# Feed-forward stage of a fused layer: barrier removed, scales spread by TensorE, second layer begun twelve steps into the next group

### What is the reference?

```python
xp = x @ W_in + b_in                       # attention-like layer
ig, fg = sigmoid(xp @ W_ig + b_ig), sigmoid(xp @ W_fg + b_fg)
hs = scan(h = fg*h + ig*((xp @ W_B + b_B) @ B_mat))
y  = tanh(hs @ C_mat + xp @ W_D + b_D) @ W_out + b_out + xp
x  = layernorm(x + layernorm(y)*gamma + beta)
def act_quant(x):                          # per row
    scale = 127.0 / clip(max(abs(x), -1), 1e-5)
    return clip(round(x * scale), -128, 127) / scale
def weight_quant(w):                       # ternary, one scale
    scale = 1.0 / clip(mean(abs(w)), 1e-5)
    return clip(round(w * scale), -1, 1) / scale
h   = act_quant(x) @ weight_quant(w1).T    # 1024 -> 4096
h   = silu(depthwise_conv3(h) + conv_b)    # along the sequence
out = layernorm(x + act_quant(h) @ weight_quant(w2).T)
```

### What was edited?

The barrier goes. Buffers of the feed-forward stage are put by hand where buffers of the attention lie that are free early, so weights of the first layer and the first rows load during the last attention group, and each engine waits only for what it touches. The ladder's last three tiles run beside the first 30 steps of the feed-forward. The scales are spread by three small matmuls per group against the identity (`pe_dq`, in step 10) and a ScalarE copy (`act_dq`, step 11), without DRAM. The second layer of a group begins at step 12 of the next group (`M2S = NP + 12`), four steps earlier than before, and the steps of quantization are 5, 6, 7, 9, 10, 11, 13, 14.

```diff
+DQP = 10
-QUANT_AT = {5: 0, 6: 1, 8: 2, 9: 3, 11: 4, 12: 5, 14: 6, 15: 7}
-NSTEP = NP * (NG + 2) + 3
+QUANT_AT = {5: 0, 6: 1, 7: 2, 9: 3, 10: 4, 11: 5, 13: 6, 14: 7}
+M2S = NP + 12
+NSTEP = M2S + NP * NG + 3
-LAST_SLOT = 24 * NAG + 30
+NSLOT = 24 * NAG
+LADDER_STEPS = 30
...
     def sp_stage_b(sp):
-        sp.wait_ge(r1_st, 16 * NT)
-        sp.wait_ge(r1q_st, 16 * (NT + 1))
-        sp.wait_ge(lad_v, LV * NT)
-        sp.wait_ge(lad_g, LG * NT)
-        sp.nop().then_inc(stage_done, 1)
...
     def sp_stage_c(sp):
-        sp.wait_ge(dq_mv, 1)
-        sp.dma_start(out=dq_hbm[:], in_=dqrow[:]).then_inc(dq_st, 16)
+        for i in range(4):
+            sp.wait_ge(tb_st[i], 16 * NU // 4)
+        wait_attention(sp, 0)
         for qd in range(4):
...
             if qd == 0:
-                sp_group_loads(sp, 0)
-        sp_group_loads(sp, 1)
+                wait_stream_done(sp)
+                sp_group_r1q(sp, 0)
+        sp_group_r1q(sp, 1)
...
+    def pe_dq(pe, g):
+        pe.wait_ge(lad_g, LG * (2 * g + 3))
+        if g >= 2:
+            pe.wait_ge(mx_v, 3 * (g - 2) + 1)
+        for t, c0, c1 in ((2 * g, 1, 128), (2 * g + 1, 0, 128), (2 * g + 2, 0, 3)):
+            o = (t - 2 * g) * 128 + c0 - 1
+            mm = pe.matmul(ps_t[:, o:o + c1 - c0],
+                           dqcols[:, t:t + 1].to_broadcast([128, 128]), s_idf[:, c0:c1],
+                           start=True, stop=True)
+        mm.then_inc(dq_mm, 1)
...
     def pe_stage_c(pe):
-        pe.wait_ge(stage_done, 1)
-        pe.transpose(ps_t[0:NT, 0:128], dqcols[:], s_idf[:]).then_inc(dq_tr, 1)
-        for i in range(NP * (NG + 2)):
+        pe.wait_ge(z_ev, 8 * NAG)
...
+        pe_dq(pe, 0)
+        for i in range(M2S + NP * NG):
             L, p = divmod(i, NP)
-            q, g2 = L - 1, L - 2
+            q, (g2, p2) = L - 1, divmod(i - M2S, NP)
+            if tile_piece(NSLOT + i, 0) is not None:
+                pe_transposes(pe, tile_piece(NSLOT + i, 0))
+            if i == M2S:
+                pe.wait_ge(lad_v, LV * (NT - 1) + 4)
             if g2 >= 0:
-                for j in range(8 * p, 8 * p + 8):
+                for j in range(8 * p2, 8 * p2 + 8):
                     pe_m2(pe, g2, j)
...
+            if p == DQP and L + 1 < NG:
+                pe_dq(pe, L + 1)
...
     def dve_stage_c(v):
-        v.wait_ge(stage_done, 1)
...
-            k = (i - 4) // 4 - 2 * NP // 4
+            k = (i - 4 - M2S) // 4
             if i % 4 == 0 and 0 <= k < 4 * NG:
                 dve_o_half(v, k // 2, k % 2)
+            if i < LADDER_STEPS:
+                dve_tile(v, NSLOT + i)
...
+    def act_dq(a, g):
+        a.wait_ge(dq_mm, g + 1)
+        if g >= 2:
+            a.wait_ge(h_ev, NP * (g - 1))
+        a.activation(dqs[g % 2][:], ps_t[:, 0:HW], AF.Copy).then_inc(dq_cp, 1)
...
     def act_stage_c(a):
-        a.wait_ge(stage_done, 1)
-        a.wait_ge(cw_v, 2)
...
-            tn = (i - 9) // 8 - 2 * NP // 8
-            if i % 8 == 1 and 0 <= tn < 2 * NG:
+            tn = (i - M2S - 9) // 8
+            if (i - M2S) % 8 == 1 and 0 <= tn < 2 * NG:
                 act_o_square(a, tn)
...
+            if p == DQP + 1 and L + 1 < NG:
+                act_dq(a, L + 1)
+            if i < LADDER_STEPS:
+                act_tile(a, NSLOT + i)
+            if i == LADDER_STEPS:
+                wait_ladder(a)
```

More of the change, by code:

```diff
@@ L168, in build_nc @@
     w2q_hbm = nc.dram_tensor("w2q_hbm", [DH, H], F8, kind="Internal").ap()
-    dq_hbm = nc.dram_tensor("dq_hbm", [NT, 128], F32, kind="Internal").ap()
     r1_hbm = nc.dram_tensor("r1_hbm", [EXT, H], F32, kind="Internal").ap()
@@ L175, in build_nc @@
     st_c = contextlib.ExitStack()
-    def sb(stack, name, shape, dt=F32):
-        return stack.enter_context(nc.sbuf_tensor(name, shape, dt))
     def psum(stack, name, shape):
@@ L184, in sem @@
         return root.enter_context(nc.semaphore(name))
[L187 to L236, removed]
+    SIZES = {"small": 3616, "win": 32768, "wdx": 32768 + 16640, "wout": 32768,
+             "stream": RS * 4 * SW, "tern": 8192, "mid": 23936, "z": 16640, "ladder": 24576}
@@ new lines, in build_nc, with at @@
+    start, fill = {}, {}
+    off = (nc.sbuf_base + 31) // 32 * 32
+    for reg, size in SIZES.items():
+        start[reg] = fill[reg] = off
+        off += size
+    def at(reg, name, shape, dt=F32):
+        size = 4 if dt == F32 else 1 if dt == F8 else 2
+        for n in shape[1:]:
+            size *= n
+        t = nc.alloc_sbuf_tensor_at(name, shape, dt, offset=fill[reg])
+        fill[reg] += (size + 31) // 32 * 32
+        assert fill[reg] <= start[reg] + SIZES[reg], (name, reg)
+        return t
@@ new lines, in build_nc @@
+    s_idf = at("small", "s_idf", [128, 128])
+    s_mean = at("small", "s_mean", [128, 2])
+    dqcols = at("small", "dqcols", [128, NT])
+    s_convw = at("small", "s_convw", [128, 3 * 32])
+    s_convb = at("small", "s_convb", [128, 32])
+    s_cw = at("small", "s_cw", [128, 3 * 32])
+    s_mhalf = at("small", "s_mhalf", [128, 1])
+    acol = [at("small", f"acol{i}", [128, 8]) for i in range(2)]
+    tcl = [at("small", f"tcl{i}", [128, 12]) for i in range(2)]
+    s_qmask = at("small", "s_qmask", [128, NT])
@@ new lines, in build_nc @@
+    s_qm127 = at("small", "s_qm127", [128, NT])
+    s_hsel = at("small", "s_hsel", [GM, 1])
+    s_ones = at("small", "s_ones", [128, 128])
+    s_binc = at("small", "s_binc", [128, 8])
+    s_boutc = at("small", "s_boutc", [128, 8])
+    tacc = at("small", "tacc", [128, 2 * NU])
+    tsum = at("small", "tsum", [128, 2])
+    trec = at("small", "trec", [128, 2])
+    hs0 = at("small", "hs0", [S, 1])
+    bG = at("small", "bG", [GM, 1])
+    bgate = at("small", "bgate", [GM, 1])
+    bbc = at("small", "bbc", [128, 8])
@@ new lines, in build_nc @@
+    bst = [at("small", f"bst{i}", [128, 12]) for i in range(2)]
+    mv = [at("small", f"mv{i}", [128, 2]) for i in range(2)]
+    lc = at("small", "lc", [128, 16])
+    W_hi, W_lo = [], []
+    for reg, n in (("win", "Win"), ("wdx", "WD"), ("wout", "Wout")):
+        W_hi.append(at(reg, n + "_hi", [128, 8 * H], BF16))
+        W_lo.append(at(reg, n + "_lo", [128, 8 * H], BF16))
+    X_hi = [at("wdx", f"X_hi{i}", [128, 8 * AWM], BF16) for i in range(2)]
+    X_lo = [at("wdx", f"X_lo{i}", [128, 8 * AWM], BF16) for i in range(2)]
@@ new lines, in build_nc @@
+    stream = [at("stream", f"stream{i}", [128, SW]) for i in range(RS)]
+    tk = [at("tern", f"tk{i}", [128, 1024], I16) for i in range(2)]
+    tb = [at("tern", f"tb{i}", [128, 1024], F8) for i in range(4)]
+    pB_h = at("mid", "pB_h", [128, 8 * AWM], BF16)
+    pB_l = at("mid", "pB_l", [128, 8 * AWM], BF16)
+    yf = [at("mid", f"yf{i}", [128, AWM]) for i in range(2)]
+    CA = at("mid", "CA", [81, H], BF16)
+    hsA = [at("mid", f"hsA{i}", [81, AWM], BF16) for i in range(2)]
+    gs = [at("mid", f"gs{i}", [GM, 2 * AWM]) for i in range(3)]
@@ new lines, in build_nc @@
+    WG_hi = at("mid", "WG_hi", [128, 8 * GM], BF16)
+    WG_lo = at("mid", "WG_lo", [128, 8 * GM], BF16)
+    bmt = at("mid", "bmt", [128, 8 * S])
+    wigt = at("mid", "wigt", [128, 8 * S])
+    wfgt = at("mid", "wfgt", [128, 8 * S])
+    zS = [at("z", f"zS{i}", [128, 8 * AWM]) for i in range(2)]
+    xtm = at("ladder", "xtm", [128, H])
+    t_s = at("ladder", "t_s", [128, H])
+    ab = at("ladder", "ab", [128, H])
+    q_i = at("ladder", "q_i", [128, H], I16)
+    q_b = at("ladder", "q_b", [128, H], BF16)
@@ L237, in build_nc @@
+    s_gamb = at("ladder", "s_gamb", [128, H])
+    s_betb = at("ladder", "s_betb", [128, H])
     ps_a = psum(st_b, "ps_a", [128, 2048])
@@ L240, in build_nc @@
     st_b.close()
[L243 to L261, removed]
+    for reg in SIZES:
+        if reg != "small":
+            fill[reg] = start[reg]
+    w1q = at("win", "w1q", [128, 8 * DH], F8)
+    w2q = at("wout", "w2q", [128, 32 * H], F8)
+    hact = at("wdx", "hact", [128, RING * GW])
+    r1qg = [at("stream", f"r1qg{i}", [128, 8 * RQW], BF16) for i in range(2)]
+    hpre = [at("stream", f"hpre{i}", [128, 2 * HW]) for i in range(2)]
+    sc_a = [at("stream", f"sc_a{i}", [128, 2 * GW]) for i in range(2)]
+    habs = [at("tern", f"habs{i}", [128, 2 * GW]) for i in range(2)]
+    rmax2 = at("tern", "rmax2", [128, 2 * GW])
+    rmax = at("tern", "rmax", [128, GW])
+    hq_b = [at("mid", "hq_b0", [128, 32 * GW], BF16), at("z", "hq_b1", [128, 32 * GW], BF16)]
+    hq_i = [at("mid", f"hq_i{i}", [128, 4 * GW], I16) for i in range(2)]
+    dqs = [at("mid", f"dqs{i}", [128, HW]) for i in range(2)]
+    o_t = [at("ladder", f"o_t{i}", [128, H]) for i in range(2)]
+    sq_t = at("ladder", "sq_t", [128, H], BF16)
     ps_m1 = [psum(st_c, f"ps_m1_{i}", [128, 1024]) for i in range(2)]
@@ L266, in build_nc @@
     st_c.close()
-    stage_done = sem("stage_done")
     c_early = sem("c_early")
@@ L316, in build_nc @@
     tb_st = [sem(f"tb_st{i}") for i in range(4)]
-    dq_tr = sem("dq_tr")
-    dq_mv = sem("dq_mv")
-    dq_st = sem("dq_st")
```

(154 more changed lines are left out.)

### What does the profiler show before the change?

One profiled execution on the slowest core, in us unless ns is written; L12 is line 12 of the kernel. 1 busy time (PEld: TensorE's weight loads), 2 busy tenths in 40 slices (PEclk: granted clock), 3 DMA queues, 4 the chain that ended last, 5 costly groups with the idle time before them and its releaser, 6 DMA issues.

```text
span 1292.6 us, 25870 instructions; the slowest of 8 cores (1284.2 to 1292.6 us)
## 1 busy us (share of the span) xinstructions
PE 1106.4 (86%) x8427; PEld 840.1 (65%) x8427; DVE 858.7 (66%) x1553; ACT 739.2 (57%) x1171; POOL 231.3 (18%) x392
## 2 busy tenths in 40 slices
PE   2986899999999999999950376889898989898977
PEld 0554688989888888888840254556565656565533
DVE  4126526363647777776545298989797979797940
ACT  4136547576544647473312186868686868686831
POOL 0014001111125445463222000000000000000111
PEclk9989899999999999999985698889898989898989
DMA  8457778878547878674110662000202020201012
GB/s 259 142 181 267 211 227 235 257 219 270 183 138 209 226 209 269 201 260 150 48 58 35 169 160 59 22 8 18 78 18 78 18 78 18 78 18 50 17 65 82
DMA packets 88126, 170.79 MB, mean 132 GB/s; under 512 B 33581, under 2 KB 51681, under 8 KB 87994
## 3 DMA queue, kind: packets, MB, share of 16 engines
q1 hardware_dynamic: 80354, 147.67, 39.0%
q10 hardware_dynamic: 7640, 21.47, 4.8%
HBM read 133.17 MB, written 29.65 MB: 126 GB/s over the span
## 4 chain that ended last, share of the span: by engine, by line
PE 53%; DVE 14%; issue 12%; ACT 10%; DMA 6%; POOL 2%; SPq 1%; DVEq 1%; ACTq 0%; POOLq 0%
PE ps_a L588 12%; PE ps_a L589 12%; PE ps_a L590 12%; PE ps_o L638 6%; PE ps_m L657 4%; DVE hpre L976 4%; ACT sc_a L1253 3%; ACT hq_b L1275 2%; DVE sc_a L957 2%; DMA o_t<-r_hbm 2%; DMA stream<-W_in 2%; DVE sc_a L965 1%; DVE hq_i L1003 1%; PE ps_tr L494 1%; ACT hact L1264 1%
## 5 line engine op out<-in xcount | busy, mean ns | idle before, releaser
L657 PE MATMUL ps_m<-r1qg,w1q 128*128 128x258 bf16 x2048 | 264.5, 286 | 38.0 <-DVE hpre L976 23.3
L657 PEld LDWEIGHTS ps_m<-r1qg,w1q 128*128 128x128 fp8e4 x2048 | 207.2, 102 | 98.0 <-issue 44.9
L638 PE MATMUL ps_o<-w2q,hq_b 128*128 128x512 fp8e4 x1024 | 243.1, 385 | 1.6 <-ACT hq_b L1275 1.6
L1253 ACT ACTIVATE sc_a<-hpre,s_convb,s_cw 128x256 f32<-128x256 f32 x256 | 138.8, 589 | 98.1 <-DVE hpre L976 97.6
L638 PEld LDWEIGHTS ps_o<-w2q,hq_b 128*128 128x128 bf16 x1024 | 101.9, 100 | 106.8 <-issue 10.0
L588 PE MATMUL ps_a<-X_hi,Win_hi 128*128 128x256 bf16 (+1 forms) x512 | 140.2, 274 | 23.3 <-DVE Win_lo L704 23.3
L588 PE MATMUL ps_a<-pB_h,WD_hi 128*128 128x256 bf16 (+1 forms) x512 | 141.4, 276 | 10.3 <-DVE WD_lo L704 10.3
L589 PE MATMUL ps_a<-pB_l,WD_hi 128*128 128x256 bf16 (+1 forms) x512 | 141.7, 277 | 0.0
L588 PE MATMUL ps_a<-X_hi,Wout_hi 128*128 128x256 bf16 (+1 forms) x512 | 139.3, 272 | 2.5 <-DVE Wout_lo L704 1.3
L590 PE MATMUL ps_a<-pB_h,WD_lo 128*128 128x256 bf16 (+1 forms) x512 | 141.2, 276 | 0.0
L589 PE MATMUL ps_a<-X_lo,Win_hi 128*128 128x256 bf16 (+1 forms) x512 | 140.6, 275 | 0.0
(11 more groups left out here) (142 smaller groups left out, 1923.7 us busy)
## 6 DMA issues: line engine op xcount, KB each, us to landing
stream<-w1t_f SPq DMA_DIRECT2D x64, 512.0 KB, 6.9
stream<-w2t_f SPq DMA_DIRECT2D x64, 512.0 KB, 5.5
stream<-xo_fm SPq DMA_DIRECT2D x16, 520.0 KB, 6.0
stream<-xq_fm SPq DMA_DIRECT2D x16, 520.0 KB, 4.8
xtm<-x_tm ACTq DMA_DIRECT2D x16, 512.0 KB
r_hbm<-ab ACTq DMA_DIRECT2D x16, 512.0 KB
o_t<-r_hbm SPq DMA_DIRECT2D x16, 512.0 KB, 3.9
out_tm<-o_t SPq DMA_DIRECT2D x16, 512.0 KB, 2.7
```

The lines of the kernel that those rows point to most:

```text
L638: mm = pe.matmul(ps_o[:, nh * 512:(nh + 1) * 512], hq_b[g % 2][:, c * GW + si * 128:c * GW + si * 128 + 128], w2q[:, c * H + nh * 512:c * ...
L657: mm = pe.matmul(ps_m1[n % 2][:, i * 512:i * 512 + HW], w1q[:, c * DH + m * 128:c * DH + m * 128 + 128], r1qg[L % 2][:, c * RQW + 1:c * RQ ...
L1253: a.activation(sc_a[n % 2][:, i * GW:(i + 1) * GW], hpre[n % 2][:, i * HW + 1:i * HW + 1 + GW], AF.Identity, bias=s_convb[:, m:m + 1], sca ...
```

### How fast was the old version?

| what | us |
|---|---|
| time, median of 3 runs (lowest, highest) | 1293.49 (1293.44, 1295.07) |
| the profiled execution's own time | 1294.44 |
| its span, slowest core (of cores 1284.2 to 1292.6) | 1292.6 |
| stretch 660 to 735: PE busy, DVE busy | 10.6, 29.4 |
| stretch 735 to 780 (first group): PE busy, DVE busy of 45 | 32.6, 42.5 |
| stretch 913 to 977 (64 us, 390 matmuls, one group): PE, DVE, ACT busy | 59.7, 57.4, 47.3 |
| starts of the first layer's matmuls in three steps running | 941.74, 945.24, 948.74 |
| eight matmuls of the second layer (one step) | 1.89 |
| one tile's ladder among the last three, in series | 14.65 |
| of it VectorE: 1.29 + 0.22 + 1.29 + 1.30 + 1.30 + 0.22 + 1.23, and the quantization 0.81 with a reciprocal | 7.9 |

### What was predicted before the run?

VectorE with its waits was taken to set a steady group's 64 us. The sum was 1293.5 - 50 (gains) + 52 (six groups) + 8 (first stall), about 1304 us; predicted 1303, range 1275 to 1322.

### Faster or slower?

The edit hardly moved the run time (-0.45%).

The changed kernel takes 1288.40 us (median of 5 runs, 1288.08 to 1289.04) against 1294.01 (5 runs): a ratio of 0.9955, 95% interval 0.994 to 0.9969. It is 5.6 us faster, although its first layer starts 66 us earlier. The profiled execution has a span of 1287.5 us, before 1292.6.

The account below looks back on a forecast made before the run.

Parts of the forecast that it names:

- the price of the steady groups: Steady feed-forward groups: 64 us each becomes 71 to 72, plus 2 to 3 for half clock; six cost 45 to 60.
- the start: Last attention eviction to first layer: feed-forward begins at about 665 instead of 730.5; 24 us return, net gain 42 us.
- the kind of the price: Step 15: second layer needs the eighth cast, from step 14's quantization; VectorE stalls 5 to 6 us per group.
- the relief in step 5: Per group, the DMA wait of 1.4 us before the maximum goes.
- the clock counted twice: Per group, TensorE returns at half clock after idling, adding 2 to 3 us beyond 71 to 72.
- six groups instead of five: Steady loop: the longer period was charged to six groups, 45 to 60 us together.
- The first stall: First wait of VectorE from the earlier second layer, charged apart from the six groups: 6 to 9 us, 8 summed.
- The shorter end: End of kernel: four second-layer steps move into the first groups' idle TensorE, saving 4 x 1.9 = 7.6 us.

### Why was the prediction wrong?

Forecast was 1303 us, slower, with a range of 1275 to 1322; the kernel takes 1288.4 against 1294.0. The time lies in the range, the direction was wrong. The main cause of the measured outcome is that the change has two halves that nearly cancel. The early start alone, with the second layer left sixteen steps behind, gains 47.0 us (1247.96 against 1294.94) and is the fastest kernel measured. Beginning the second layer at step 12 loses nearly all of it: 40.4 us between that kernel and the changed one, and 37.0 us when it is done alone on the kernel before (1331.93). What is left is 5.6 us. The step that failed is the price of the steady groups: the wait that causes it was foreseen, but it was put at 52 us and measured 34.5.

**Right: the start.** It was said that the first layer would begin at about 665 and that three tiles with 24 us of VectorE's time would come back in the first two groups, net 42. It began at 664.8. In the kernel with the early start alone, the stretch to the first quantization is 18.5 us longer than before and the next group 5.4: 23.9 us.

**Right: the kind of the price.** It was said that in step 15 the second layer waits for a cast made from the quantization in step 14, and holds up the first layer behind it. In the changed kernel VectorE waits 8.00 us there, eviction 14 to eviction 15 takes 10.9 us (said: 8 to 9, and 2 to 3 for the clock), and the five steps behind it run at TensorE's 3.5 us: 17.5 us in all. With the second layer left sixteen steps behind, no wait for a cast is left and a group takes 63.5 us instead of 71.7. With only the first layer of step 15 moved ahead of the second layer's matmuls, the changed kernel takes 1274.4 us instead of 1288.4.

**Wrong: the relief in step 5, and with it the clock counted twice.** A group was put at 64 us, with 5 to 6 more for the stall, 2.7 more for the steps behind it and 1.4 less for a load before the maximum: 71 to 72 was written, though these terms add to 70.3 to 71.3. Then 2 to 3 us were added for TensorE coming back at half clock. A group takes 71.7 in all, and 64.7 before (mean of five; 64.0 was read from one). From eviction to eviction, means of the same five periods, steps 5 to 15, with the stall and the half clock in them, take 7.9 us more (forecast 7 to 9), steps 15 to 4 take 2.3 more (2.7), and from step 4 to step 5, where the maximum is waited for, 3.2 us less (1.4). In the kernel before, that last stretch took 11.3 us in the group read for the forecast, where it takes 8.4 in the changed kernel (889.52 to 897.88):

```profile
910.86 0.69 DVE L976 SCALAR_TENSOR_TENSOR hpre<-ps_m,dqs 128x516 f32<-128x516 f32 x1
...
922.14 0.70 DVE L976 SCALAR_TENSOR_TENSOR hpre<-ps_m,dqs 128x516 f32<-128x516 f32 x1 [2.22 <-PE ps_m L657]
```

In these two groups TensorE's wait for the maximum fell from 4.70 to 3.02 us, and the four broadcasts and sixteen matmuls behind it, at half clock before (1.19 and 3.65 us), took 0.68 and 2.87. The forecast had left that half clock in step 5 and added another in step 15. So the new wait took over part of the old one's cost, and the price per group is 7.0 us, where 7.5 to 10 were used.

**Wrong: six groups instead of five.** The last group with a first layer also has a stall, but the stretch behind it was not TensorE's to lose: from the seventh quantization to the eighth it takes 59.6 us against 60.1. Before, TensorE waited there 7.15 us for the maximum, which VectorE had late because a load of `o_t` held it for 7.53 us; so the stall fell into a wait that was there already. The kernel before:

```profile
1234.94 0.75 DVE L1037 SCALAR_TENSOR_TENSOR o_t<-ps_o,acol,o_t 128x512 f32<-128x512 f32 x1 [7.53 <-DMA o_t<-r_hbm]
...
1236.83 1.19 PE L677 MATMUL ps_s<-s_idf,acol 128*128 128x128 f32 x4 [7.15 <-DVE acol L992]
```

And the changed kernel, where TensorE does not wait there:

```profile
1240.69 0.61 PE L724 MATMUL ps_s<-s_idf,acol 128*128 128x128 f32 x4
```

The price of the steady groups was forecast at 45 to 60 us, 52 in the sum, and is 5 x 7.0 - 0.5, about 34.5. These 17 us are the miss: 1303 less 17 is 1286 us.

**Small terms.** The first stall was put at 8 us, in the middle of 6 to 9; it is 11.3 (75.6 against 64.3 us in that group with and without the early second layer). The shorter end was put at 7.6 us and is 9.0. With these two, 1286 becomes 1288.

The forecast set a gain of 50 us against a price of 60, both right in kind; measured, the gain is 65.7 - 23.9 + 9.0 = 50.8 and the price 34.5 + 11.3 = 45.8. So an error of a quarter in the price decided the direction.

How much of the early start's 47 us is due to the scales through TensorE instead of DRAM, and how much to the loads beside the attention, was not tried, nor was a second layer begun at step 13, 14 or 15. Why the groups of the early start alone are 1.2 us shorter than before is open.

### What carries over to other kernels?

When a stage is moved closer to the one that feeds it, count from the last piece: its producer's step, the consumer's latency behind it, and what stands behind the waiting instruction in the same engine's program order. Four steps won at the end (9 us once) were paid with 7 us in every group, since the wait lies in the loop and the gain outside it. And when a new wait is added to a loop that has one, follow one whole period with both in it: here the second took over part of the first one's cost, clock included, and in the last group a wait in front of an existing wait cost nothing.

### What did the runs show of the hardware that was not expected?

The granted clock did not answer to a wait by its length alone. After waits of 3.02 and 2.99 us for the maximum, in the changed kernel and in the one with step 15's first layer moved ahead of the second layer, the four broadcast matmuls behind them took 0.68 us in both; but the sixteen of the first layer that follow took 2.87 us in one and 1.94 in the other. The second of these, to be held against the lines at 894.23 and 894.75 of the changed kernel:

```profile
889.75 0.68 PE L726 MATMUL ps_s<-s_idf,acol 128*128 128x128 f32 x4 [2.99 <-DVE acol L1038]
...
890.27 1.94 PE L684 MATMUL ps_m<-r1qg,w1q 128*128 128x258 bf16 x16
```

In that second kernel six groups have a wait of 2.99 us there: the four matmuls behind it took 0.68 us twice and 1.19 or 1.20 four times. Around step 15 of the changed kernel, two waits of 3.45 and 2.40 us left everything from 862 to 871.5 at the lower of the two levels: four second-layer matmuls in 1.87 us instead of 1.02, sixteen of the first layer in 3.65 instead of 1.94. The mean clock of a group fell from 0.95 to 0.90.

The Trainium skill, in "TensorE: Matmul & The Clock Gate", section "HAM oscillation — how this bites in real kernels", tells of a loop in which a wait for DMA in every pass sends the next pass back to the slow clock. The trace agrees, with waits for ScalarE's casts in place of the DMA: the stretch at half clock comes back in step 15 of each steady group, where the sixteen matmuls take 3.49 to 3.65 us.
